# Filling the sorted rows in the mix stage, with its small statistics in SBUF

### What does this kernel compute?

```python
x = x + jnp.tanh(g_xattn[0]) * _L0_xattn_ref(_layernorm(x), ctx, ctx, Wt, Wp, Wg, Wz, gamma, beta)
x = x + jnp.tanh(g_ffn[0]) * _L0_ffn_ref(_layernorm(x), w_router, wi, wo)
x = x + jnp.tanh(g_xattn[1]) * _L1_xattn_ref(_layernorm(x), ctx, mask, Wq, Wk, Wv, Wo, rel_bias)
x = x + jnp.tanh(g_ffn[1]) * _L1_ffn_ref(_layernorm(x), gate_w, e_bias, gate_proj, up_proj, down_proj, ...)

def _L0_xattn_ref(inp_q, inp_k, inp_v, Wt, Wp, Wg, Wz, gamma, beta):
    t = jnp.einsum('oc,bcd->bod', Wt, inp_v)
    p = jnp.einsum('oc,bcd->bod', Wp, inp_q)
    g = jnp.einsum('oc,bcd->bod', Wg, inp_k)
    ...
    att = jnp.einsum('bgcd,bgcd->bg', pg, gg) * SCALE
    x = att[:, :, None, None] * tg
    x = jnp.einsum('goc,bgcd->bgod', Wz, x)
    mean = x.mean(axis=(2, 3), keepdims=True)
    var = x.var(axis=(2, 3), keepdims=True)
    xn = (x - mean) / jnp.sqrt(var + EPS)
    xn = xn.reshape(b, C, d) * gamma[None, :, None] + beta[None, :, None]
    return xn + inp_v * RESID
```

### What does the change do?

Three things change. The four fills move out of attend into the mix block: GpSimd makes zeros and marks in a tile of their own at that block's start, SyncE issues the eight stores behind its last input load, and the block's SyncE program ends only when they have landed. SyncE's input loads of mix become a loop of 4 turns with two steps each, in place of 8 written-out steps, and the two small stores of zeros come behind it. And the small statistics that VectorE kept in spare columns of a PSUM tile (the sums, their products, mean and variance of the new x) are kept in SBUF tiles.

```diff
--- before.py
+++ after.py
@@ -143,7 +143,7 @@
             pool.wait_ge(made, 3)
 
 
-def mix(nc, A, C, X2, XN):
+def mix(nc, A, C, X2, XN, kept):
 
 
     STEPS, NB = B // 4, 4
@@ -179,7 +179,6 @@
         s3 = sb("s3", [P, 3, NB])
         t1 = sb("t1", [P, NB])
         t2 = sb("t2", [P, NB])
-        sdr = sb("sdr", [P, NB])
         va = sb("va", [P, NB])
         sdu = sb("sdu", [P, NB])
         ab = sb("ab", [P, 2, NB])
@@ -187,6 +186,7 @@
         zc, z = sb("zc", [P, 2, W]), sb("z", [P, W])
         x1 = sb("x1", [P, 2, W])
         stat2 = sb("stat2", [P, NB, 6])
+        mv2 = sb("mv2", [P, NB, 2])
         sd2 = sb("sd2", [P, NB])
         rs2, mr2 = sb("rs2", [P, NB]), sb("mr2", [P, NB])
         xn = sb("xn", [P, 2, W])
@@ -195,10 +195,8 @@
         psP, psG, psU = (ps(n, [P, W]) for n in ("psP", "psG", "psU"))
         psS = ps("psS", [P, 512])
         psT = ps("psT", [P, 512])
-        sums = psS[:, 0:3 * NB].rearrange("p (a b) -> p a b", b=NB)
-        mv2 = psS[:, 4 * NB:6 * NB].rearrange("p (a b) -> p a b", b=2)
-        ps1, ps2 = (psS[:, k * NB:(k + 1) * NB] for k in (6, 7))
-
+
+        kept.stage(m)
         w_in, wz_in, bdz_up, w_up, w2_made, w_split, gbt_up = (sem(n) for n in ("w_in", "wz_in", "bdz_up", "w_up", "w2_made", "w_split", "gbt_up"))
         in_ready = [sem(f"in_ready{p}") for p in range(2)]
         in_free, var1, sd1_ready, xn_ready, hi_ready, lo_ready = (sem(n) for n in ("in_free", "var1", "sd1_ready", "xn_ready", "hi_ready", "lo_ready"))
@@ -211,7 +209,7 @@
         zeros_up, dummies = sem("zeros_up"), sem("dummies")
         s_front, s_back, c_high = (sem(n) for n in ("s_front", "s_back", "c_high"))
         zc_ready, z_ready = sem("zc_ready"), sem("z_ready")
-        C["spent"] = range(w_in.num, z_ready.num + 1)
+        C["spent"] = range(kept.spare_up.num, z_ready.num + 1)
         block = ctx.enter_context(nc.Block(no_gpsimd_drain=True))
 
         x_d = A["x"].rearrange("b p d -> p b d")
@@ -237,12 +235,13 @@
                 sp.dma_start(xin[:, p], x_d[:, bass.ds(n * NB, NB), :]).then_inc(in_ready[p], 16)
                 sp.dma_start(cin[:, p], c_d[:, bass.ds(n * NB, NB), :]).then_inc(in_ready[p], 16)
 
-            for n in range(STEPS):
-                front(n, n % 2, n // 2)
-                if n == 2:
-                    sp.wait_ge(zeros_up, 1)
-                    sp.dma_start(X2[DUMMY:ROWS, :], zero[:]).then_inc(dummies, 16)
-                    sp.dma_start(XN[DUMMY:ROWS, :], zero[:]).then_inc(dummies, 16)
+            with sp.Fori(0, STEPS // 2) as h:
+                front(h * 2, 0, h)
+                front(h * 2 + 1, 1, h)
+            sp.wait_ge(zeros_up, 1)
+            sp.dma_start(X2[DUMMY:ROWS, :], zero[:]).then_inc(dummies, 16)
+            sp.dma_start(XN[DUMMY:ROWS, :], zero[:]).then_inc(dummies, 16)
+            kept.sync(sp, zero[:])
             sp.wait_ge(dummies, 32)
 
         @block.gpsimd
@@ -250,6 +249,7 @@
             pool.sem_inc(in_free, 2)
             pool.sem_inc(z_ready, 2)
             nc.gpsimd.memset(zero[:], 0.0).then_inc(zeros_up, 1)
+            kept.gpsimd(pool)
             pool.wait_ge(w_up, 1)
             nc.gpsimd.tensor_tensor(wl[:], wraw[:], wh[:], ALU.subtract).then_inc(w_split, 1)
 
@@ -427,19 +427,19 @@
                 if ahead:
                     x_stats(*ahead)
                 dve.wait_ge(s_ready, n + 1)
-                c(nc.vector.tensor_copy(s3[:], sums))
-                nc.vector.scalar_tensor_tensor(ps1, sums[:, 0, :], 4.0, s3[:, 0, :], ALU.mult, ALU.mult)
-                c(nc.vector.tensor_tensor(t2[:], sums[:, 1, :], s3[:, 1, :], ALU.mult))
-                c(nc.vector.tensor_tensor(t2[:], sums[:, 2, :], t2[:], ALU.subtract))
-                nc.vector.tensor_tensor(va[:], ps1, t2[:], ALU.mult).then_inc(va_ready, 1)
+                c(nc.vector.tensor_copy(s3[:], psS[:, 0:3 * NB].rearrange("p (a b) -> p a b", b=NB)))
+                nc.vector.scalar_tensor_tensor(t1[:], s3[:, 0, :], 4.0, s3[:, 0, :], ALU.mult, ALU.mult)
+                c(nc.vector.tensor_tensor(t2[:], s3[:, 1, :], s3[:, 1, :], ALU.mult))
+                c(nc.vector.tensor_tensor(t2[:], s3[:, 2, :], t2[:], ALU.subtract))
+                nc.vector.tensor_tensor(va[:], t1[:], t2[:], ALU.mult).then_inc(va_ready, 1)
                 dve.wait_ge(sdu_ready, n + 1)
-                c(nc.vector.reciprocal(sdr[:], sdu[:]))
-                c(nc.vector.scalar_tensor_tensor(ps2, sums[:, 0, :], 2.0, sdr[:], ALU.mult, ALU.mult))
+                c(nc.vector.reciprocal(t1[:], sdu[:]))
+                c(nc.vector.scalar_tensor_tensor(t2[:], s3[:, 0, :], 2.0, t1[:], ALU.mult, ALU.mult))
                 if isinstance(n, int) and n == 0:
                     dve.wait_ge(gbt_up, 2)
-                c(nc.vector.tensor_scalar(ab[:, 0, :], ps2, gbt[:, 0:1], None, ALU.mult))
-                c(nc.vector.tensor_tensor(ps1, sums[:, 1, :], ab[:, 0, :], ALU.mult))
-                nc.vector.tensor_scalar(ab[:, 1, :], ps1, -1.0, gbt[:, 1:2], ALU.mult, ALU.add).then_inc(ab_ready, 1)
+                c(nc.vector.tensor_scalar(ab[:, 0, :], t2[:], gbt[:, 0:1], None, ALU.mult))
+                c(nc.vector.tensor_tensor(t1[:], ab[:, 0, :], s3[:, 1, :], ALU.mult))
+                nc.vector.tensor_scalar(ab[:, 1, :], t1[:], -1.0, gbt[:, 1:2], ALU.mult, ALU.add).then_inc(ab_ready, 1)
                 if not isinstance(n, int) or n >= 1:
                     logits(n - 1)
                 if ahead:
@@ -1085,6 +1085,30 @@
         self.answer_rows = [(PART_B[q] * TOP + 2 * E1) * P for q in range(2)]
         self.YT = [nc.dram_tensor(f"answers{q}", (2 * self.answer_rows[q], D), F32, kind="Internal").ap() for q in range(2)]
 
+    def stage(self, m):
+        self.marks = m.sb("marks", [P, 2, 2, E1, 2])
+        self.spare_up, self.spare_in = m.sem("spare_up"), m.sem("spare_in")
+
+    def gpsimd(self, pool):
+        nc = self.nc
+        nc.gpsimd.memset(self.marks[:], 0.0).then_inc(self.spare_up, 1)
+        pool.wait_ge(self.spare_up, 1)
+        for q in range(2):
+            for kind in range(2):
+                last = nc.gpsimd.iota(self.marks[:, q, kind, :, 1].bitcast(I32), [[P, E1]], base=(PART_B[q] * TOP + E1 * kind) * P, channel_multiplier=1)
+        last.then_inc(self.spare_up, 1)
+
+    def sync(self, sp, zero):
+
+        sp.wait_ge(self.spare_up, 2)
+        for q in range(2):
+            heads = self.XS[q][0:E1 * REGION[q], :].rearrange("(t r) n -> r t n", r=REGION[q])[0:P]
+            spare = self.XS[q][E1 * REGION[q] + P:E1 * (REGION[q] + P) + P, :].rearrange("(t p) n -> p t n", p=P)
+            for kind, rows_ in enumerate((heads, spare)):
+                sp.dma_start(rows_[:, :, 0:D], zero.unsqueeze(1).to_broadcast([P, E1, D])).then_inc(self.spare_in, 16)
+                sp.dma_start(rows_[:, :, D:WIDE], self.marks[:, q, kind]).then_inc(self.spare_in, 16)
+        sp.wait_ge(self.spare_in, 128)
+
 
 class Router:
 
@@ -1110,9 +1134,9 @@
         self.row = m.sb("row", [P, 2, TOP // 2, WIDE])
         self.XH = nc.dram_tensor("normed_rows", (B * S, D), F32, kind="Internal").ap()
         sems = ("made", "gw_in", "var", "sd_up", "rs_up", "ln_step", "ln_up", "xh_in", "xt_up", "es_up", "es_read", "summed",
-                "masks_up", "idx_up", "row_up", "step", "fill_up", "filled")
+                "masks_up", "idx_up", "row_up", "step")
         (self.made, self.gw_in, self.var, self.sd_up, self.rs_up, self.ln_step, self.ln_up, self.xh_in, self.xt_up, self.es_up, self.es_read, self.summed,
-         self.masks_up, self.idx_up, self.row_up, self.step, self.fill_up, self.filled) = (m.sem(n) for n in sems)
+         self.masks_up, self.idx_up, self.row_up, self.step) = (m.sem(n) for n in sems)
         self.row_in = [m.sem(f"row_in{r}") for r in range(2)]
         self.sent = [m.sem(f"sent{r}") for r in range(2)]
         self.link = None
@@ -1140,30 +1164,6 @@
         nc.gpsimd.affine_select(out=self.below[:], in_=self.below[:], compare_op=ALU.is_gt, fill=0.0,
                                 base=0, pattern=[[1, NG], [-1, NG]], channel_multiplier=0).then_inc(self.made, 1)
         pool.wait_ge(self.made, 2)
-
-    def fill_marks(self, q):
-
-        return self.s1[:, q * 4 * E1:(q + 1) * 4 * E1].rearrange("p (k e a) -> p k e a", k=2, a=2)
-
-    def make_fill(self, pool):
-        nc = self.nc
-        nc.gpsimd.memset(self.xn[:, 0, :], 0.0)
-        nc.gpsimd.memset(self.s1[:], 0.0).then_inc(self.fill_up, 1)
-        pool.wait_ge(self.fill_up, 1)
-        for q in range(2):
-            for kind in range(2):
-                last = nc.gpsimd.iota(self.fill_marks(q)[:, kind, :, 1].bitcast(I32), [[P, E1]], base=(PART_B[q] * TOP + E1 * kind) * P, channel_multiplier=1)
-        last.then_inc(self.fill_up, 1)
-
-    def store_fill(self, sp, q, kind):
-
-        sp.wait_ge(self.fill_up, 2)
-        if kind == 0:
-            rows_ = self.XS[q][0:E1 * REGION[q], :].rearrange("(t r) n -> r t n", r=REGION[q])[0:P]
-        else:
```

(9 more changed lines are left out.)

### What did one profiled run look like?

How to read it: one execution, slowest core, us unless ns; L and a number is a source line. 1 busy time by engine, 2 the same in 40 slices (tenths; PEclk the granted TensorE clock), 3 DMA queues, 4 the chain that set the end, 5 groups by cost and what they waited for, 6 DMA issues and landing times. The chain is left out here.

```text
span 1513.0 us, 28032 instructions
## 1 busy us (share of the span) xinstructions
PE 1191.6 (79%) x9258; PEld 1086.0 (72%) x9258; DVE 925.8 (61%) x2119; ACT 784.3 (52%) x2201; POOL 515.1 (34%) x580
## 2 busy tenths in 40 slices
PE   3786119997799999999999999975798667778674
PEld 2664018987789998888888888874687656668664
DVE  4775955543666666678767787774876233224666
ACT  3665114553466667655657565554664444435441
POOL 3442253554000001100355005632524656555441
PEclk8666559999899999999999999997899988889887
DMA  3432843553822000000233003324845545444985
GB/s 96 149 129 83 175 150 92 168 153 50 246 64 64 8 1 23 29 8 2 69 108 106 15 22 127 123 88 134 263 131 145 168 144 159 138 131 146 283 281 212
DMA packets 139522, 177.12 MB, mean 117 GB/s; under 512 B 21984, under 2 KB 120448, under 8 KB 139392
## 3 DMA queue, kind: packets, MB, share of 16 engines
q1 hardware_dynamic: 110928, 122.62, 28.2%
q0 software_dynamic: 17792, 43.14, 8.8%
q10 hardware_dynamic: 10672, 9.65, 1.9%
HBM read 107.28 MB, written 68.09 MB: 116 GB/s over the span
## 5 line engine op out<-in xcount | busy, mean ns | idle before, releaser
L1621 ACT ACTIVATE attend_s<-attend_s,attend_less 128x128 f32<-128x128 f32 x512 | 198.4, 391 | 109.2 <-DVE attend_less L1762 103.5
L2272 POOL DMA_INDIRECT answers<-moe_yb,moe_dst x160 | 157.5, 984 | 188.8 <-ACT moe_yb L2351 98.0
L1574 POOL TENSOR_TENSOR router_xn<-rest_acc,router_mv 128x512 f32<-128x512 f32 x12 | 12.5, 1043 | 422.0 <-DVE router_rs L1232 371.6
L81 PE MATMUL moe_psU<-moe_wh,moe_xl 128*128 (+1 forms) x384 | 118.3, 308 | 0.7 <-issue 0.7
L2418 DVE TENSOR_TENSOR moe_it<-moe_it,moe_psU 128x256 f32<-128x256 f32 x96 | 40.1, 418 | 127.0 <-issue 64.9
L82 PE MATMUL moe_psU<-moe_wl,moe_xh 128*128 (+1 forms) x384 | 116.6, 304 | 0.8 <-issue 0.8
L83 PE MATMUL moe_psU<-moe_wh,moe_xh 128*128 (+1 forms) x384 | 116.2, 303 | 0.3 <-issue 0.3
L2581 PE MATMUL moe_psI<-const_ident,moe_it 128*128 128x128 f32 x192 | 41.9, 304 | 92.2 <-DVE moe_il L2414 82.0
L1200 POOL DMA_INDIRECT slots<-router_row,router_idx x80 | 82.4, 1031 | 79.0 <-DMA router_row<-normed_rows 57.5
L1639 ACT ACTIVATE attend_pt<-attend_psS 128x1024 f32<-128x1024 f32 x64 | 65.5, 1024 | 84.1 <-PE attend_psS L1913 82.7
L1760 DVE SCALAR_TENSOR_TENSOR attend_s<-attend_psS,held_bias 128x1024 f32<-128x1024 f32 x64 | 77.9, 1218 | 45.1 <-PE attend_psS L1906 42.5
(11 more groups left out here) (387 smaller groups left out, 4197.2 us busy)
## 6 DMA issues: line engine op xcount, KB each, us to landing
moe_xg<-slots SPq DMA_DIRECT2D x160, 129.0 KB
moe_both<-answers SPq DMA_DIRECT2D x28, 512.0 KB
router_row<-normed_rows SPq DMA_DIRECT2D x40, 256.0 KB
layer_raw<-in_wi_dram SPq DMA_DIRECT2D x8, 1024.0 KB, 4.9
layer_raw<-in_wo_dram SPq DMA_DIRECT2D x8, 1024.0 KB, 6.6
slots<-router_xn SPq DMA_DIRECT2D x4, 2048.0 KB, 10.9
moe_raw<-in_gex_dram SPq DMA_DIRECT2D x17, 384.0 KB
moe_both<-normed_rows SPq DMA_DIRECT2D x24, 256.0 KB
```

Of the source, the lines that this page charges most:

```text
L81: pe.matmul(out, wl, mh, start=first, stop=False)
L1621: last = nc.scalar.activation(s[:, g, j, :], s[:, g, j, :], ACT.Exp, bias=less[:, g, j:j + 1], accum_out=sm[:, g, j:j + 1])
L2272: nc.gpsimd.indirect_dma_start(out=R.YT[q], out_offset=bass.IndirectOffsetOnAxis(ap=dst[:, r % NM, s:s + 1], axis=0), in_=yb[:, r % NY, s, ...
```

### What were the times without the change?

| what | value |
|---|---|
| three runs | 1514.86, 1509.21, 1509.99 us; median 1509.99 us |
| the profiled execution's own time | 1514.86 us |
| its span | 1513.0 us |
| VectorE busy over the span | 925.8 us (61%) |
| TensorE busy over the span | 1191.6 us (79%) |
| DMA queue of SyncE (q1) | 122.62 MB, 28.2% of 16 engines' span |

### Faster or slower?

The edit cost 1.2% of the run time.

The changed kernel took 1528.23 us (median of 4 runs, 1524.50 to 1534.19) against 1509.60 us before (4 runs, 1508.07 to 1514.86). The ratio is 1.012, 95% interval [1.008, 1.0163]: 18.6 us slower. The profiled execution was a long one, 1540.32 us with a span of 1538.4 us; by its trace the last stage, moe, starts 18.9 us later than before (its first load at 1061.70 against 1042.80 us). The other 6.5 us by which the two spans differ lie in moe, whose code the change leaves alone. The loss to be explained is the 18 to 19 us ahead of it.

The account below looks back on a forecast made before the run. At the end of mix, a serial VectorE, ScalarE and TensorE chain was the limit, then DMA work on the fills: 1510 + 4 (fills) - 1 (statistics) = 1513 us, 8 times in 10 between 1507 and 1520.

Parts of the forecast that it names:

- statistics in SBUF save VectorE 1 us: Mix: about 0.01 us saved per operation (171 ns PSUM target, 162 ns within SBUF), some twelve in eight steps, 1 us.
- The step on the fills: End of mix: four fills need 38 us, with the stage's 14.5 us 52 us of DMA work; end 3 to 4 us later.
- The 2 us added for the last completion: End of mix: some 2 us from the DMA work's end, about 154 us, until the last completion is seen, 156 us.
- The rival that 8-byte writes and stores slow each other until 165 us: End of mix: sharing DMA engines, fills end near 165 us, kernel takes 1522 us; chance of slower overall 0.2.
- The step on attend: Attend: fills leave the queue, but GpSimd waited 302 us for VectorE's statistics anyway; 0 us back.
- The loop of loads: Mix input loads: the loop has slack of several us; no time added to the sum.

### Why was the prediction wrong?

The kernel became 18.6 us slower (ratio 1.012 [1.008, 1.0163]), where 3 us more, 1513 us in all, had been forecast.

**The main cause.** The change moved VectorE's small statistics of the mix stage from spare PSUM columns to SBUF. There they collide with GpSimd, which runs 128x1024 operations of 2.35 us on SBUF in the same stage: a VectorE operation on 128x4 numbers waits inside its own busy time until GpSimd's is over. In the changed kernel the scaling by the inverse deviation took 1192 ns in the mean (170 before) and the product of mean and inverse deviation 1806 ns (162 before); with a third operation, held in a single step, that makes 23.3 us over eight steps on the engine whose chain paces the stage. The stage ended 18.35 us later; part of the 23.3 us went into a wait of 4.9 us for a matmul that VectorE had before and no longer has. With the statistics alone in SBUF, and nothing else of the change, the ratio was 1.0124 [1.0092, 1.0157]; with the statistics alone put back in PSUM, and all the rest of the change kept, 0.9988 [0.9968, 1.0009]. Cutting the two GpSimd operations that VectorE meets there into pieces of 128x256, with VectorE's code left as it was, brought the ratio down to 1.0038 [1.0017, 1.0060].

**The step that failed: statistics in SBUF save VectorE 1 us.** In place of 1 us less, the move made the stage end 18 to 19 us later: 18.35 us with the whole change, 19.1 us with this part of it alone. The forecast compared two mean durations, 171 ns into PSUM and 162 ns within SBUF, and multiplied the difference. Both numbers hold, for operations that meet nothing: in the steps in which it did not meet GpSimd the scaling took 161 ns in the changed kernel too. But the means of before contained no case of the new situation. The operation within SBUF that was taken for comparison stands in the chain where GpSimd is idle, and several of the ones to be moved ran right beside GpSimd's, each with an input in PSUM. The old trace had shown both sides: the product of mean and inverse deviation, with its input in PSUM, passed in 0.16 us inside GpSimd's addition (54.02 us, with the addition from 53.89 to 56.27), and one small copy from SBUF to SBUF took 1262 ns where its median was 165. That copy started at 26.89 and ended at 28.15 us, GpSimd's subtraction at 28.12. The mean of that copy, 302 ns, hides it. From the same trace the size could be estimated: in the step around 50 us the scaling starts 1.8 us, and the product 2.25 us, before the end of the GpSimd operation beside it, so two such meetings a step, of about 2 us each.

The Trainium skill's page "SBUF — State Buffer", section "Who interferes with whom", states this rule: VectorE and GpSimd share one pair of SBUF ports, a VectorE instruction with two SBUF inputs contends with a GpSimd instruction that reads SBUF, copies and tensor-with-scalar operations within SBUF can contend too, where they run in a mode that uses both port pairs, and the second to start is blocked for the whole of the other's instruction. By that rule the traces agree in each point tried: the two-input operations and the one-input scaling (1.64 us held) wait to the end of GpSimd's, within 0.03 us, and the ones with a PSUM input don't.

**The step on the fills held, but was about 2 us too large.** The forecast was that four fills in mix bring the DMA engines' work to about 52 us from the last input load on, and the end of the stage 3 to 4 us later; 4 us went into the sum. With the statistics in PSUM and the fills in mix the engines were busy without a pause from 102 us on, were done at about 152.5 us in place of 154, and the next stage's first load came at 154.13 us, 1.75 us later than before. The 2 us added for the last completion were about right (1.5 us); the work on the fills was put 1 to 2 us too high. The rival that 8-byte writes and stores slow each other until 165 us did not come about. In the changed kernel itself even the 1.75 us are hidden, since the longer steps leave the fills time: the issue of the last one starts at 146.02 us, the DMA engines' share falls to 0.10 between 159 and 160 us, and the stage ends at 170.73 us, 0.96 us after VectorE's last copy, as before.

**The step on attend held.** Nothing was expected back from taking the fills out of attend; from its first load to GpSimd's first scatter there are 368.4 and 368.6 us in the two kernels with them, and 367.5 to 369.7 us in the six without.

**The loop of loads held, as far as the runs show.** It was not tried alone; with it and the fills, and the statistics in PSUM, the last input load was issued at 101.87 us against 101.88 before, and the kernel took 1509.52 us against 1510.10 us.

### What carries over to other kernels?

Where an operand lies is part of an operation's price only together with what the other engines do at that moment: before VectorE's small operations are moved to SBUF, look in the timeline at what GpSimd runs beside them, and at the longest of the SBUF operations that are there already. An input kept in PSUM can be what keeps a serial chain free of GpSimd. Where it must be SBUF, shorter operations on GpSimd bound each wait, and moving only some of the operands hands the wait to the next operation in the chain.

### What did the runs show of the hardware that was not expected?

- Such a wait is booked as busy time of the waiting operation. The idle columns do not show it: the three held operations had 0.3 us of idle time each before them in all eight steps together, before the change and after. Signs of it are a small operation that takes many times what it takes elsewhere (1806 ns against 162 ns), a maximum far above the median (1262 against 165 ns for the copy), and an end within 0.03 us of that of a GpSimd operation.
- What holds the operation is what it reads: with only its output moved to PSUM the scaling still took 1380 ns in the mean (one profiled execution), with only one input moved 162 ns.
- Not every operation within SBUF is held. In the changed kernel a reciprocal from SBUF to SBUF started at 55.63 us and took 0.18 us, inside GpSimd's addition (55.49 to 57.87), just ahead of the product that took 2.05 us. Over eight steps the reciprocals stayed between 166 and 179 ns. Four BATCH_NORM_STATS2 and four BATCH_NORM_AGGREGATE within SBUF (53.33 to 54.74 and 54.89 to 55.27 us) ran inside GpSimd's subtraction (52.94 to 55.53) in their usual times; the longest BATCH_NORM_AGGREGATE of all took 183 ns.
- After each GpSimd operation VectorE gets its turn even when the next GpSimd operation is ready: with a 128x1024 operation in four pieces, three VectorE operations in a row took 0.66, 0.64 and 0.66 us, one piece each. GpSimd's four pieces took 2.78 us in that step, against 2.35 us for the one operation.
- The traces also have a case the other way round, which no run tried alone. In the changed kernel GpSimd's subtraction started at 52.94 us, inside VectorE's 128x1024 addition of two SBUF tiles (52.07 to 53.30), and took 2.59 us; before, it started just behind that addition (51.54, after 51.51) and took 2.38 us. Over eight steps its median went from 2383 to 2552 ns.
